# First token tile of x by halves, the first weights between its loads

**Trace summary.** How to read it: one execution, slowest core, us unless ns; L and a number is a source line. 1 busy time by engine, 2 the same in 40 slices (tenths; PEclk the granted TensorE clock), 3 DMA queues, 4 the chain that set the end, 5 groups by cost and what they waited for, 6 DMA issues and landing times.

```text
span 509.1 us, 7015 instructions
## 1 busy us (share of the span) xinstructions
PE 501.8 (99%) x2305; PEld 417.0 (82%) x2305; DVE 350.7 (69%) x549; ACT 252.1 (50%) x431; POOL 211.2 (41%) x235
## 2 busy tenths in 40 slices
PE   8999999999999999999999999999999999999997
PEld 7787888888888888888888888888888888787996
DVE  3989575666566666575677465767767568987884
ACT  5655434532433454444433343455464567986742
POOL 3887034530014445544542002375876662663000
PEclk9999999999999999999999999999999999999999
DMA  7864201242322433333111012416341340000167
GB/s 242 170 176 159 84 21 42 83 82 63 73 95 76 110 124 80 109 82 104 42 63 41 0 76 93 141 44 227 111 155 47 103 175 12 0 1 1 24 103 206
DMA packets 78488, 46.35 MB, mean 91 GB/s; under 512 B 50548, under 2 KB 70004, under 8 KB 78452
## 3 DMA queue, kind: packets, MB, share of 16 engines
q1 hardware_dynamic: 78036, 45.52, 30.6%
q10 hardware_dynamic: 416, 0.39, 0.3%
HBM read 32.00 MB, written 13.89 MB: 90 GB/s over the span
## 4 chain that ended last, share of the span: by engine, by line
PE 86%; DVE 3%; ACT 2%; issue 1%; POOL 0%; DVEq 0%; ACTq 0%
PE out_ps L689 14%; PE out_ps L690 14%; PE out_ps L691 14%; PE up_ps L689 14%; PE up_ps L690 13%; PE up_ps L691 13%; PE out_ps L783 1%; PE out_ps L781 1%; PE out_ps L784 1%; DVE hid_lo L1218 1%; DVE up_ps L1207 1%; ACT up_ps L940 1%; ACT hid_hi L949 0%; DVE u L1207 0%; DVE mix L1232 0%
## 5 line engine op out<-in xcount | busy, mean ns | idle before, releaser
L947 ACT ACTIVATE hid_hi<-up_ps 128x512 fp32r<-128x512 f32 x159 | 95.3, 600 | 130.7 <-DVE up_ps L1207 99.1
L579 POOL TENSOR_TENSOR wu_lo<-stage_up,wu_hi 128x896 fp32r<-128x896 f32 x32 | 68.4, 2139 | 197.0 <-ACT wu_hi L957 197.0
L689 PE MATMUL out_ps<-hid_hi,wd_hi 128*128 128x512 f32 x352 | 137.5, 391 | 0.5 <-POOL wd_lo L585 0.5
L691 PE MATMUL out_ps<-hid_hi,wd_lo 128*128 128x512 f32 x352 | 137.1, 389 | 0.0
L690 PE MATMUL out_ps<-hid_lo,wd_hi 128*128 128x512 f32 x352 | 137.0, 389 | 0.0
L1207 DVE TENSOR_TENSOR up_ps<-up_ps,u 128x512 f32<-128x512 f32 x141 | 98.3, 698 | 54.1 <-PE up_ps L691 50.0
L689 PE MATMUL up_ps<-x_hi,wu_hi 128*128 128x512 f32 x329 | 129.0, 392 | 1.8 <-POOL x_lo L615 1.1
L690 PE MATMUL up_ps<-x_lo,wu_hi 128*128 128x512 f32 x329 | 128.3, 390 | 0.0
L691 PE MATMUL up_ps<-x_hi,wu_lo 128*128 128x512 f32 x329 | 128.1, 389 | 0.0
L1215 DVE SCALAR_TENSOR_TENSOR hid_lo<-up_ps,hid_hi 128x512 fp32r<-128x512 f32 x159 | 108.5, 683 | 24.1 <-ACT hid_hi L947 24.0
L689 PEld LDWEIGHTS out_ps<-hid_hi,wd_hi 128*128 128x128 f32 x352 | 66.1, 188 | 14.5 <-POOL wd_lo L585 0.9
(11 more groups left out here) (140 smaller groups left out, 423.3 us busy)
## 6 DMA issues: line engine op xcount, KB each, us to landing
held_share<-spill SPq DMA_DIRECT2D x12, 512.0 KB, 2.8
stage_up<-in_L_cond_expert_wi_dram SPq DMA_DIRECT2D x32, 128.0 KB, 2.8
stage_dn<-in_L_cond_expert_wo_dram SPq DMA_DIRECT2D x16, 256.0 KB, 3.0
stage_dn<-in_L_cond_share_wo_dram SPq DMA_DIRECT2D x12, 256.0 KB, 4.3
back<-held_share SPq DMA_DIRECT2D x12, 256.0 KB, 3.6
stage_up<-in_L_cond_share_wi_dram SPq DMA_DIRECT2D x22, 128.0 KB, 3.8
spill<-held_share SPq DMA_DIRECT2D x6, 256.0 KB, 3.7
mix<-in_x_dram SPq DMA_DIRECT2D x4, 256.0 KB, 3.0
```

What stands on the lines that cost most here:

```text
L579: pool.tensor_tensor(wu_lo[:, j, :, :], stage_up[:, j, 1:8, :], wu_hi[:, j, :, :].bitcast(f32), ALU.subtract).then_inc(wu_ready, 1)
L689: pe.matmul(ps, hi_w, hi_m, start=start, stop=False, skip_group_check=True)
L691: return pe.matmul(ps, lo_w, hi_m, start=False, stop=stop, skip_group_check=True)
L947: act.activation(dst, src, ACT.Relu).then_inc(hi_done, 1)
```

**Old kernel.**

| | before |
|---|---|
| median of 3 runs, us | 510.93 (510.43 to 510.96) |
| profiled execution, us | 510.86 |
| its span, us | 509.1 |
| TensorE matmul busy | 501.8 us, 99% |
| TensorE weight load busy | 417.0 us, 82% |
| VectorE / ScalarE / GpSimd busy | 350.7 / 252.1 / 211.2 us |
| granted TensorE clock | 1.00 of full |
| one 512-column matmul in the chain of waits | 0.23 us |
| busy of 4.30 us, 9.00 to 13.30: PE, VectorE, ScalarE, GpSimd | 3.90, 3.19, 3.86, 3.48 us |
| busy of 6.70 us, 13.30 to 20.00: PE, VectorE, ScalarE, GpSimd | 6.61, 6.47, 5.23, 5.07 us |

**Reference program.**

```python
def _L0_cond_ref(...):
    s0 = _dense(hidden_states, share_wi[0], share_wo[0])      # relu(x @ wi) @ wo, inner size 1024
    s1 = _dense(hidden_states, share_wi[1], share_wo[1])
    s2 = _dense(hidden_states, share_wi[2], share_wo[2])
    out_a, out_b = ...                                        # the same with experts type_idx, type_idx + 1
    expert_out = out_a * wa + out_b * wb
    g = softmax(relu(concat([expert_out[:, 0], s0[:, 0], s1[:, 0], s2[:, 0]]) @ gate_w1) @ gate_w2)
    return expert_out * g0 + s0 * g1 + s1 * g2 + s2 * g3
...
x = x + _L0_cond_ref(x, itok_B_0_2, ...)
x = x + _L1_cond_ref(x, itok_B_0_15, ...)                     # gelu(x @ fc1) @ [fc2; experts[index]] + biases
```

**Patch.** The first tile's x is handled in two halves of 256 tokens. `FIRST_X` lists the six pieces (tile, block of values, first and last token, place of the operand). The first half is turned into other banks (`up_ps[2]`, `aux_ps`) than the second (`out_ps`), each half is cast, has its remainder taken, is multiplied by the hi and lo weights as halves (256 columns), and is kept raw by itself. The products with the remainder of x stay whole (512 columns). On TensorE the second half's transposes now stand behind the first half's hi products. On the load queue, the second transfer of x waits until ScalarE's small copy (`table`) has ended, behind which ScalarE issues the load of the first weights; the wait for the first transfer's arrival ahead of the third is gone.

```diff
@@ -76,6 +76,12 @@
 
 
     HOME = {"11": 0, "22": 0, "21": 1, "12": 2}
+
+
+
+    FIRST_X = [(0, 0, 0, T // 2, 0, X_B11), (0, 1, 0, T // 2, 0, X_B21),
+               (0, 0, T // 2, T, 0, X_B11), (0, 1, T // 2, T, 0, X_B21),
+               (1, 0, 0, T, 1, 0), (1, 1, 0, T, 0, X_B22)]
 
     def made_of(s):
         return ["11", "22", "21", "12"] if s else USED
@@ -206,6 +212,11 @@
         out_ps = [[bank(f"out_ps{t}{k}") for k in range(DK)] for t in range(TB)]
         aux_ps = bank("aux_ps")
 
+        def first_bank(n):
+
+            t, k, _, _, _, _ = FIRST_X[n]
+            return [up_ps[2], aux_ps][k] if n < DK else out_ps[t][k]
+
 
         ROWS_PS = [[(out_ps[0][0], 0), (out_ps[0][0], D), (out_ps[0][1], 0), (out_ps[0][1], D)],
                    [(out_ps[1][0], 0), (out_ps[1][0], D), (out_ps[1][1], 0), (aux_ps, 0)]]
@@ -229,6 +240,7 @@
         x_out = [sem(f"x_out{b}") for b in range(B)]
         zeros_made = sem("zeros_made")
         ident_made = sem("ident_made")
+        table_made = sem("table_made")
         x_turned = sem("x_turned")
         x_back = sem("x_back")
         raw_kept = sem("raw_kept")
@@ -321,9 +333,9 @@
                 for h in range(2):
                     sp.dma_start(nat_x[:, t, 2 * h:2 * h + 2, :], x_rows[:, 4 * t + 2 * h:4 * t + 2 * h + 2, :])\
                         .then_inc(x_loaded[2 * t + h], 16)
-                if t == 0:
-
-                    sp.wait_ge(x_loaded[0], 16)
+                    if (t, h) == (0, 0):
+
+                        sp.wait_ge(table_made, 1)
             load_pair(1, share_wi[0], share_wo[0])
             load_pair_down(0, share_wi[0], share_wo[0])
             for j in range(2, J):
@@ -428,7 +440,7 @@
 
             def keep_x(b):
 
-                sp.wait_ge(x_back if b else raw_kept, 4)
+                sp.wait_ge(x_back if b else raw_kept, 4 if b else len(FIRST_X))
                 src = spill[:, :, :] if b else mix[:, 0:TB, :, :].rearrange("p t k n -> p (t k) n")
                 sp.dma_start(held_x[b].rearrange("n p t -> p n t"), src).then_inc(x_out[b], 16)
 
@@ -699,40 +711,64 @@
             def turn_x(t, h):
                 pe.wait_ge(x_loaded[2 * t + h], 16)
                 for k in range(DK):
+                    ps = first_bank(k if (t, h) == (0, 0) else DK * (t + 1) + k)
                     for j in range(2 * h, 2 * h + 2):
-                        mm = pe.transpose(out_ps[t][k][:, j * P:(j + 1) * P], nat_x[:, t, j, k * P:(k + 1) * P],
-                                          ident[:, :])
-                    if h:
+                        mm = pe.transpose(ps[:, j * P:(j + 1) * P], nat_x[:, t, j, k * P:(k + 1) * P], ident[:, :])
+                    if h or t == 0:
                         mm.then_inc(x_turned, 1)
 
-            def first(t):
+            def first(t, n, w):
+
 
                 blocks = USED[2 * t:2 * t + 2]
                 banks = [[up_ps[0], up_ps[1]], [up_ps[2], aux_ps]][t]
-                x_at = [[(0, X_B11), (0, X_B21)], [(1, 0), (0, X_B22)]][t]
+                _, k, c0, c1, b, op = FIRST_X[n]
+                for blk, ps in zip(blocks, banks):
+
+                    pe.matmul(ps[:, c0:c1], w[:, J - 1, 2 * k + BLOCK[blk][0], :], x_hi[:, b, op, c0:c1],
+                              start=k == 0 and c0 == 0 and w is wu_hi, stop=False, skip_group_check=True)
+
+            def first_low_x(t):
+                blocks = USED[2 * t:2 * t + 2]
+                banks = [[up_ps[0], up_ps[1]], [up_ps[2], aux_ps]][t]
                 for k in range(DK):
-                    b, op = x_at[k]
-                    pe.wait_ge(first_x_hi, 2 * t + k + 1)
-                    if (t, k) == (0, 0):
-                        pe.wait_ge(first_hi, 1)
-                    for blk, ps in zip(blocks, banks):
-                        pe.matmul(ps[:, :], wu_hi[:, J - 1, 2 * k + BLOCK[blk][0], :], x_hi[:, b, op, :],
-                                  start=k == 0, stop=False, skip_group_check=True)
-                    if (t, k) == (0, 0):
-                        pe.wait_ge(first_w, 1)
-                    for blk, ps in zip(blocks, banks):
-                        pe.matmul(ps[:, :], wu_lo[:, J - 1, 2 * k + BLOCK[blk][0], :], x_hi[:, b, op, :],
-                                  start=False, stop=False, skip_group_check=True)
-                    if t == 0:
-                        turn_x(1, k)
-                for k in range(DK):
-                    b, op = x_at[k]
-                    pe.wait_ge(first_x, 2 * t + k + 1)
+                    n = 2 * (t + 1) + k
+                    _, _, _, _, b, op = FIRST_X[n]
+                    pe.wait_ge(first_x, n + 1)
                     for blk, ps in zip(blocks, banks):
                         mm = pe.matmul(ps[:, :], wu_hi[:, J - 1, 2 * k + BLOCK[blk][0], :], x_lo[:, b, op, :],
                                        start=False, stop=k == DK - 1, skip_group_check=True)
                         if k == DK - 1:
                             mm.then_inc(up_done, 1)
+
+            def first_step():
+
+                pe.wait_ge(first_hi, 1)
+                pe.wait_ge(first_x_hi, 1)
+                first(0, 0, wu_hi)
+                pe.wait_ge(first_x_hi, 2)
+                first(0, 1, wu_hi)
+                turn_x(0, 1)
+                pe.wait_ge(first_w, 1)
+                first(0, 0, wu_lo)
+                first(0, 1, wu_lo)
+                pe.wait_ge(first_x_hi, 3)
+                first(0, 2, wu_hi)
+                pe.wait_ge(first_x_hi, 4)
+                first(0, 3, wu_hi)
+                turn_x(1, 0)
+                first(0, 2, wu_lo)
+                first(0, 3, wu_lo)
+                turn_x(1, 1)
+                first_low_x(0)
+                pe.wait_ge(raw_kept, 2)
+                pe.wait_ge(first_x_hi, 5)
+                first(1, 4, wu_hi)
+                first(1, 4, wu_lo)
+                pe.wait_ge(first_x_hi, 6)
+                first(1, 5, wu_hi)
+                first(1, 5, wu_lo)
+                first_low_x(1)
 
             def up(s, name):
                 if s >= NS:
@@ -804,7 +840,7 @@
                     if j == 0 and p and blk in ("11", "22"):
                         pe.wait_ge(out_taken[t], evacuated(t, p - 1))
                 if s == 0 and blk in ("11", "22"):
-                    pe.wait_ge(raw_kept, {("11", 0): 1, ("11", 1): 2, ("22", 0): 3, ("22", 1): 4}[blk, k])
+                    pe.wait_ge(raw_kept, {("11", 0): 3, ("11", 1): 4, ("22", 0): 5, ("22", 1): 6}[blk, k])
                     if blk == "22":
                         pe.wait_ge(t_made[0], 3)
                 cols = slice(k * P, (k + 1) * P)
@@ -872,16 +908,14 @@
 
             def warm(n):
                 for _ in range(n):
-                    pe.matmul(up_ps[2][:, 0:P], zeros[:, :], zeros[:, :], start=True, stop=True)
+                    pe.matmul(up_ps[0][:, 0:P], zeros[:, :], zeros[:, :], start=True, stop=True)
 
             pe.wait_ge(zeros_made, 1)
             warm(6)
             pe.wait_ge(ident_made, 3)
             turn_x(0, 0)
-            turn_x(0, 1)
             warm(1)
-            first(0)
-            first(1)
+            first_step()
             for it in range(NS):
                 if it == 0:
                     first_operands()
@@ -1046,41 +1080,41 @@
 
             def first_high(n):
 
-                t, k = divmod(n, DK)
+                _, _, c0, c1, b, op = FIRST_X[n]
                 act.wait_ge(x_turned, n + 1)
-                b, op = [(0, X_B11), (0, X_B21), (1, 0), (0, X_B22)][n]
-                act.copy(x_hi[:, b, op, :], out_ps[t][k][:, :]).then_inc(first_x_hi, 1)
+                act.copy(x_hi[:, b, op, c0:c1], first_bank(n)[:, c0:c1]).then_inc(first_x_hi, 1)
 
             def keep_raw(n):
 
-                t, k = divmod(n, DK)
-                act.wait_ge(x_turned, 2 * t + 2)
+                t, k, c0, c1, _, _ = FIRST_X[n]
+                act.wait_ge(x_turned, 2 * t + 4)
                 act.wait_ge(first_x, n + 1)
-                if n == 3:
+                if n == 5:
                     act.wait_ge(t_made[0], 3)
-                act.copy(mix[:, t, k, :], out_ps[t][k][:, :]).then_inc(raw_kept, 1)
+                act.copy(mix[:, t, k, c0:c1], first_bank(n)[:, c0:c1]).then_inc(raw_kept, 1)
+
 
 
             act.wait_ge(zeros_made, 1)
-            act.copy(table[:, :], zeros[:, 0:1])
+            act.copy(table[:, :], zeros[:, 0:1]).then_inc(table_made, 1)
             act.wait_ge(ident_made, 3)
             w0 = stage_up[:, 0, 0:4, :].rearrange("p s c -> p (s c)")
             act.dma_start(w0.rearrange("p (k n) -> p k n", k=DK),
                           share_wi[0][:, 0:2 * P].rearrange("(k p) n -> p k n", p=P)).then_inc(up_loaded[0], 32)
-            first_high(0)
-            first_high(1)
-            keep_raw(0)
-            keep_raw(1)
-            first_high(2)
-            first_high(3)
-            keep_raw(2)
+            for n in range(4):
+                first_high(n)
+            for n in range(4):
```

(21 more changed lines are left out.)

**Estimate beforehand.** TensorE, busy 99% of the span, was taken as the bound. 0.8 to 0.9 us sooner at the start, 0.5 from earlier weights, less about 1.0 of queue: some 0.4 gained, 510.5 us, between 509.6 and 511.4.

**Outcome.** New time over old: 1.008, so slower.

| | before | after |
|---|---|---|
| median, us | 510.65 (510.43 to 510.96, 6 runs) | 514.49 (513.96 to 515.78, 6 runs) |
| ratio after to before, 95% interval | | 1.008 (1.007 to 1.009) |
| profiled execution, us / its span | 510.86 / 509.1 | 514.26 / 512.5 |
| granted TensorE clock, mean | 1.00 | 0.997 |

The changed kernel is 3.8 us slower, outside the range and on the side that had the smallest chance. The six runs of before include the three that stand ahead of the prediction. These lines of the profile after the change give busy time, share of the span and instructions of each engine.

The account below looks back on a forecast made before the run.

Parts of the forecast that it names:

- the side that had the smallest chance: Whole kernel: slower by over 0.2%, given a chance of 0.11.
- they land 0.7 to 0.9 us sooner: Kernel start: first weights land that much before 5.51 us, moving the first matmul from 6.09 to about 5.3 us.
- The second term of the gain: Weight pairs' loads leave about 0.9 us sooner, shortening GpSimd's sums and TensorE's 0.50 us wait for `wd_lo`; 0.5 gained.
- The strongest way to the other side: Half matmuls at weight-load pitch, first weights no sooner: second tile turned a full microsecond later, carried to the end, 511.6 us.
- The price of the halves: First tile: four transposes between matmuls and sixteen 256-column matmuls instead of eight of 512 add 1.2 to 1.8 us to TensorE's queue.
- The path behind: Second tile to first U at 18.06 us: VectorE nearly full, so TensorE's gain at `wd_lo` is mostly lost again.

Follow-up runs that it names:

- the halves alone: The changed kernel with the whole load queue of the kernel before, keeping the half-width work on the first tile: 512.84 us, ratio 1.0047.

**Why the prediction was wrong.**

**The main cause.** The first weights landed at 7.08 us instead of 5.51, because the changed load queue let transfers of x and of later weights run beside them. TensorE then idled 2.84 us, and behind that its granted clock was 0.50 until about 11 us. The new load queue by itself, with all computation as before, took 514.00 us against 510.58, 3.4 us more, where the whole change lost 3.8. With the old queue put back into the changed kernel it took 512.84 us, and 511.15 in the execution whose profile shows TensorE at full clock from the first matmul on.

**The step that failed: "they land 0.7 to 0.9 us sooner."** The first weights landed 1.6 us later instead. The prediction counted only what was queued ahead of the weights and took away the second transfer of x. It did not count what now ran at the same time. From 3 to 4 us its step did show, 145 packets of the weights instead of 115. From 4 to 5 us the weights moved 145 packets before, beside 38 of the other queue, and 68 after, beside 132. The change did two things to the queue, and each alone harmed the old kernel: without the wait ahead of the third transfer of x it took 514.34 us, with weights at 8.15 us; with the second transfer moved behind the weights it took 514.02 us, with weights at 6.58 us and that transfer at about 6.8 (part of that loss is the clock, which by the lengths was at half until about 12.4 us). The old order was not idle waiting: x had the engines first, the weights nearly alone next, and the rest after. The Trainium skill, "DMA: Bandwidth & Descriptors", section on queues, rings and completion order, says that each DMA engine takes turns between the queues that have work for it; the packet counts agree with that.

**The second term of the gain: the other weights.** The prediction also counted 0.5 us at TensorE's wait for `wd_lo`, because the loads of the weight pairs leave sooner. They left 0.8 us sooner (3.71 against 4.52), but GpSimd's first sum on them began only 0.2 us sooner (9.51 against 9.74), and `wd_lo`, behind ScalarE's cast of `wd_hi`, 2.9 us later (14.95 against 12.04). The wait did become 0.39 us shorter, from 0.50 to about 0.1 us. But with the halves alone, whose loads left no sooner than before, it became as short, so the earlier loads do not explain it.

**What it left out: the clock.** The strongest way to the other side was put at 511.6 us, one microsecond of delay. It priced lateness one for one. But with the idle time filled by matmuls on zeros the changed kernel did its first step at full clock and took 512.61 us, so the low clock cost another 1.8 to 1.9 us by the medians. From the traces: between the first matmul and the last of the first step TensorE took 8.25 us (7.57 to 15.82) in the changed kernel, and 6.83 us (6.04 to 12.87) for the same work at full clock, with the old queue, 1.4 us less. The full clock in the profile before was no promise: TensorE's idle time ahead of its first matmul was only 0.57 us there, so nothing in it said what 2.8 us would do. That TensorE can run at half pace did stand in it: its eight transposes at 3.72 us took 1.58 us, their starts 0.21 to 0.24 us apart at first and 0.11 at the end.

**The price of the halves: right in kind, too high.** The prediction added 1.2 to 1.8 us to TensorE's queue, and then took off only about 1.0 in its sum, without a reason. At full clock, from the first matmul to the last of the first step, it was 0.41 us (6.42 us before, 6.83 with the halves). The 256-column matmuls came 0.14 us apart (four in 0.56 to 0.58 us), just under the 0.15 to 0.19 assumed. The transposes were mis-sized: the 0.60 us of a group of four is first start to last end, overlap included, and the next instruction starts 0.36 us after them. Four more transposes and sixteen halves make 0.36 + 0.40 us, and about 0.35 us of that filled gaps: the old kernel took 2.91 us (6.09 to 9.00) for eight matmuls of 0.23 us and eight transposes, which make 2.56, and one of its gaps was the wait for the low weights.

**The path behind: not put to the test.** The prediction held that what TensorE gains at its wait for `wd_lo` is mostly lost again at VectorE's chain to the first U. No run had such a gain. With the halves alone and the clock full, the wait was shorter only because TensorE came later: `down` began at 13.35 us against 13.39, and that U came at 18.10 us against 18.06.

**What is left.** With the halves alone, with or without the one matmul on zeros ahead of the first step, the faster executions took 511.15 to 511.41 us, 0.6 to 0.8 us more than the medians before. In the two profiled executions (spans 509.4 and 509.1 us) the difference is 0.3 us, and all of it arises in one place far behind the change. The chain of waits of the kernel before, around 420 us:

```profile
419.36 0.61 DVE hid_lo L1218
...
420.05 0.04 issue
420.10 0.06 DVE up_ps L1207
420.16 0.49 issue
...
420.70 0.35 DVE gate_token L1280 x2
```

The same place with the whole change:

```profile
422.31 0.61 DVE hid_lo L1252
...
422.99 0.40 issue
423.39 0.06 DVE up_ps L1241
...
423.61 0.39 issue
424.00 0.34 DVE gate_token L1314 x2
```

Before, VectorE stood still for 0.49 us only behind the sum that others wait for; with the halves it stands still 0.40 us ahead of it as well, and the small operation that follows is 3.30 us late instead of 2.95. All traces of kernels with halves show this, and the three with another queue on the old computation do not. The halves give VectorE two more instructions at the start; whether that shifts the stall was not tried.

**The account for the profiled execution.** The late weights put off the first matmul by 1.48 us. The halves add 0.41, the clock 1.42, and the wait for `wd_lo` is shorter by 0.39, which makes 2.92. The operation ahead of the stall started 2.95 us later (421.62 against 418.67). The stall near 420 us adds 0.35 and the rest 0.1. The sum is 3.4 us, the difference of the spans (512.5 less 509.1).

**What stays open.** With the halves alone and about 1.3 us of idle time, some executions are near 511.3 us and others near 513.0. No profile caught one of the slower ones, so their cause is not shown. The likely one is the clock at the start. In the old kernel with only the second transfer of x moved behind the weights, TensorE had half clock until about 12.4 us in an execution whose recorded mean was 1.00, and the slower executions have that mean too. In the other traces the clock first rose at times from 4 to 6.6 us, while with the halves alone TensorE's early work ended at 4.7 us. Where the rise would have come later than that, the idle time may have put it off until behind the first step. That no slower execution came in ten runs once the idle time was filled fits this. Weights that land late by chance in some executions are not ruled out; they landed at 5.56, 5.93 and 5.53 us in the three traces with the old queue and the halves.

**What to carry to other kernels.**

A wait in a load queue may be what gives the transfer ahead of it the DMA engines. Before loads are let loose or reordered, count what will run beside the transfer that the first matmul waits for, not only what stands ahead of it. And price a longer idle time of TensorE together with a slower clock behind it: here 1.5 us of lateness became 2.9 us. Read the clock from the length of a known instruction as well as from the record.

**What the runs showed of the hardware.**

- A fall of the granted clock to 0.50 followed idle times of TensorE of 2.1, 2.8, 2.8 and 3.1 us. None followed 0.25, 0.57, 1.0, 1.24 or 1.31 us in the profiled executions.
- The fall can come behind the idle time. In the changed kernel with the wait ahead of the third transfer put back, work resumed at 6.83 us and the clock was at full until about 7.5. With the new queue on the old computation work resumed at 7.64 us and the clock fell near 8.2.
- After 3.1 us of idle time (the old kernel without the wait ahead of the third transfer) the clock stayed low until about 14.5 us, after 2.84 us until about 11 us.
- Ahead of its first change the view gives a clock of 1.00, while TensorE runs at half pace: four transposes took 1.09 us at 3.8 us, against 0.60 us at full clock. In the old kernel with only the second transfer moved behind the weights this lasted until about 12.4 us.
- Matmuls of 256 columns with a new weight load each ran 0.14 us apart (four in 0.56 to 0.58 us), not at the 0.19 us that a weight load shows when it overlaps a matmul.
